# Router of two groups computed once, first rows loaded as two batches, last batch stored by tiles

## The diff under test

The router of groups 2 and 3 becomes one computation over eight tiles: only the first scaling and the last product, which read each group's own PSUM bank, stay by group. The load of group 0's rows becomes two loads of one batch each, and the first Gram matmuls wait for each batch by itself. The last batch is stored tile by tile. The order of the lists changes on all engines. The dummy activation that has ScalarE use its SiLU table moves from the end of the list into the last feed-forward part, and one `keep_tail` moves behind the last `down`.

```diff
-            load_x(0)
+            load_first(0)
+            load_first(1)
             load_shared()
             load_gate_up()
             load_x(1)
-            load_down()
+            load_ffn()
             load_x(2)
-            load_ffn()
             load_agent()
-            load_x(3)
             load_xT(0)
             load_xT(1)
             load_xT(2)
+            load_x(3)
+            load_down()
             load_xT(3)
...
-            store(7, 1)
+            store_tile(14)
+            store_tile(15)
...
             def grams(g):
-                pe.wait_ge(s[f"ld_x{g}"], 16)
+                if g:
+                    pe.wait_ge(s[f"ld_x{g}"], 16)
                 if g == 3:
                     pe.wait_ge(s["wgu_sb"], 2)
                 for i, b in enumerate(batches_of(g)):
+                    if g == 0:
+                        pe.wait_ge(s[("ld_first", "ld_second")[i]], 16)
...
             keep_warm(0)
             keep_warm(1)
+            grams(0)
+            gram_q(0)
             keep_warm(2)
-            grams(0)
-            base_prep()
-            gram_q(0)
-            keep_warm(3)
             head_scores(0)
             grams(1)
+            keep_warm(3)
+            base_prep()
             keep_warm(4)
...
+            routed_transposes(2)
+            routed_transposes(3)
+            ffn_out(2)
             key_row(1)
-            routed_transposes(3)
...
             inner_transposes(10)
-            keep_tail(0)
+            inner_transposes(11)
             down(10)
-            inner_transposes(11)
+            down(11)
...
             down(15)
+            keep_tail(0)
             keep_tail(1)
...
+            def pair_exp():
+                act.wait_ge(s["lg"], 3)
+                act.activation(le[:, 2 * QT:NT, :], ld_[:, 2 * QT:NT, :], ACT.Exp).then_inc(s["lge"], 1)
...
+            def router_scale(g):
+                dve.wait_ge(s["rs1"], g + 1)
+                dve.wait_ge(s["ld_ffn"], 16)
+                dve.wait_ge(s["hr_ps"], g + 1)
+                dve.tensor_tensor(ls[:, gt(g), :], hr(g, ER, E), per_expert(rs1[:, gt(g)]), ALU.mult).then_inc(s["ls"], 1)
+
+            def pair_router():
+                dve.wait_ge(s["ls"], 2)
+                logits(slice(2 * QT, NT))
+
+            def pair_rank():
+                dve.wait_ge(s["lg"], 3)
+                dve.wait_ge(s["consts"], 3)
+                ranks(slice(2 * QT, NT))
+
+            def pair_gates():
+                dve.wait_ge(s["lge"], 3)
+                dve.wait_ge(s["rank"], 3)
+                gates(slice(2 * QT, NT))
+                gated(2)
+                gated(3)
...
             attn_mix(3)
             rows2(0)
-            centre_values()
-            router(2)
-            router_rank(2)
             agent_dots(0)
-            router_gates(2)
             rows2(1)
             key_max(0)
-            router(3)
-            router_rank(3)
+            router_scale(2)
+            router_scale(3)
+            pair_router()
+            pair_rank()
+            pair_gates()
             agent_dots(1)
-            router_gates(3)
-            key_max(1)
             token_scores(0)
...
             inner_scales(7)
+            inner_scales(8)
             result(10)
-            inner_scales(8)
             last_norm()
```

More of the change, by code:

```diff
@@ L40, in seq_layers @@
     PAIRS = B - 1
-    STORES = 5
+    STORES = 6
     WARM = [4, 2, 2, 2, 2, 1, 1]
@@ L352, in _ @@
             constants()
+            centring()
             head_mask()
+            tie_order()
             gate_up_norm()
-            centring()
             gate_up_value()
-            tie_order()
             root1(0)
+            root1(1)
             deviation(0)
-            root1(1)
             deviation(1)
+            root1(2)
             root2(0)
-            root1(2)
+            down_norm()
             deviation(2)
@@ L368, in _ @@
             root2(2)
-            down_norm()
             root2(3)
+            input_norm(0)
             down_value()
-            input_norm(0)
+            root3(0)
             input_value(0)
@@ L394, in _ @@
             inner_norm(5)
+            root4(0)
             root4(1)
             inner_value(4)
+            inner_norm(6)
             root4(2)
-            inner_norm(6)
             inner_value(5)
@@ L633, in _ @@
             keep_warm(5)
+            gram_q(1)
+            attn_values(0)
+            head_scores(1)
             keep_warm(6)
-            attn_values(0)
-            gram_q(1)
             attn_map(0)
-            head_scores(1)
+            agent_prep()
             gram_q(2)
             attn_out(0)
-            agent_prep()
             head_scores(2)
+            attn_values(1)
             rows1(0)
-            attn_values(1)
             gate_up_prep()
+            attn_map(1)
             experts_in(0)
-            attn_map(1)
+            attn_out(1)
             grams(3)
-            attn_out(1)
+            rows1(1)
             gram_q(3)
+            experts_in(1)
+            head_scores(3)
             attn_values(2)
-            rows1(1)
-            experts_in(1)
+            ffn_base(0)
             attn_map(2)
-            head_scores(3)
+            ffn_base(1)
+            attn_out(2)
             routed_transposes(0)
-            attn_out(2)
-            ffn_base(0)
+            attn_values(3)
+            rows1(2)
             ffn_out(0)
-            rows1(2)
-            attn_values(3)
-            experts_in(2)
             attn_map(3)
             routed_transposes(1)
-            ffn_base(1)
+            attn_out(3)
             ffn_out(1)
-            attn_out(3)
+            rows1(3)
             token_grams(0)
-            rows1(3)
+            experts_in(2)
             key_row(0)
@@ L700, in _ @@
             values(1)
+            score_columns(2)
             key_column(3)
-            score_columns(2)
             value_query(3)
@@ L708, in _ @@
             gate_up(0)
+            values(2)
             score_columns(3)
-            values(2)
             score_totals(3)
@@ L723, in _ @@
             gate_up(5)
+            gate_up(6)
             down_prep()
-            gate_up(6)
             gate_up(7)
             inner_transposes(0)
+            down(0)
             inner_transposes(1)
-            down(0)
+            gate_up(8)
+            gate_up(9)
             down(1)
-            gate_up(8)
             inner_transposes(2)
-            gate_up(9)
-            down(2)
-            inner_transposes(3)
             gate_up(10)
             gate_up(11)
+            inner_transposes(3)
+            down(2)
+            down(3)
+            gate_up(12)
             inner_transposes(4)
-            down(3)
-            down(4)
-            gate_up(12)
             inner_transposes(5)
             gate_up(13)
+            down(4)
+            down(5)
+            gate_up(14)
             inner_transposes(6)
-            down(5)
+            inner_transposes(7)
+            gate_up(15)
             down(6)
-            inner_transposes(7)
-            gate_up(14)
             down(7)
             inner_transposes(8)
-            gate_up(15)
+            inner_transposes(9)
             down(8)
-            inner_transposes(9)
             down(9)
             inner_transposes(10)
-            keep_tail(0)
+            inner_transposes(11)
             down(10)
-            inner_transposes(11)
+            down(11)
             inner_transposes(12)
-            down(11)
             inner_transposes(13)
@@ L935, in _ @@
             gram_copy(2)
+            gq_copy(1)
             av_copy(0)
-            gq_copy(1)
+            heads_exp(1)
             gq_copy(2)
-            heads_exp(1)
+            agent_copy()
             y1_copy(0)
-            agent_copy()
+            av_copy(1)
             squares1(0)
-            av_copy(1)
             gate_up_copy()
             heads_exp(2)
+            y1_copy(1)
             gram_copy(3)
-            y1_copy(1)
             gq_copy(3)
             router_exp(0)
+            squares1(1)
             av_copy(2)
-            squares1(1)
-            routed_copy(0)
             heads_exp(3)
@@ L955, in _ @@
             y1_copy(2)
-            squares2(0)
+            routed_copy(0)
             av_copy(3)
             squares1(2)
+            squares2(0)
             routed_copy(1)
+            y1_copy(3)
             squares2(1)
-            y1_copy(3)
-            router_exp(2)
             squares1(3)
+            key_exp(0)
+            pair_exp()
+            down_magnitude()
+            kT_copy(0)
             routed_copy(2)
-            key_exp(0)
-            kT_copy(0)
-            router_exp(3)
+            routed_copy(3)
             squares2(2)
             key_exp(1)
-            routed_copy(3)
-            down_magnitude()
+            score_exp(0)
             kT_copy(1)
-            score_exp(0)
             squares2(3)
@@ L979, in _ @@
             sT_copy(1)
```

(131 more changed lines are left out.)

49 lines of the change are left out of this document (24 added, 25 removed).

## The program it belongs to

```python
x = L0_attn_x                                  # (8, 256, 128) float32
x = layernorm(x + L0_attn(x))                  # 16 heads over channels, softmax of 8x8 blocks of q.T k
x = layernorm(x + L0_ffn(x))                   # base + shared + routed experts
x = layernorm(x + L1_attn(x))                  # agent attention of one token per batch
x = layernorm(x + L1_ffn(x))                   # fp4-quantized gate/up (352), silu, fp4-quantized down

# the routing in L0_ffn: 6 experts of rank 16, the best 2 of each row
logits = x @ router_W.T + router_b
gate = softmax(logits)
topk_w, topk_i = top_k(gate, 2)
sparse_w = scatter of topk_w over the experts
sparse_w = sparse_w / (sum(sparse_w) + 1e-6)
routed_out = einsum('bseo,bse->bso', einsum(x, routed_A, routed_B), sparse_w)
```

## Baseline

| | before |
|---|---|
| time, median of 3 | 113.19 us |
| time of the profiled execution | 113.1 us |
| its span in the trace | 111.3 us |
| TensorE matmul busy | 100.6 us (90%) |
| VectorE busy | 89.5 us (80%) |
| ScalarE busy | 71.5 us (64%) |
| GpSimd busy | 61.2 us (55%) |
| chain that ended last, by engine | TensorE 67%, VectorE 10%, ScalarE 9%, GpSimd 6%, issue 5% |

### Its profile

How to read it: one execution, slowest core, us unless ns; L and a number is a source line. 1 busy time by engine, 2 the same in 40 slices (tenths; PEclk the granted TensorE clock), 3 DMA queues, 4 the chain that set the end, 5 groups by cost and what they waited for, 6 DMA issues and landing times.

```text
span 111.3 us, 2237 instructions
## 1 busy us (share of the span) xinstructions
PE 100.6 (90%) x664; PEld 82.7 (74%) x664; DVE 89.5 (80%) x287; ACT 71.5 (64%) x268; POOL 61.2 (55%) x97
## 2 busy tenths in 40 slices
PE   4999989999999999998889767899999999797991
PEld 4979869999998868785848433576775787586791
DVE  0375988898779889799986999979999999989620
ACT  3036479667764467234166994776498869968982
POOL 5024245050835242703438599596479989886670
DMA  3999400000000000000000000000000000202005
GB/s 54 364 331 289 184 0 6 0 6 0 0 0 6 0 0 3 6 3 0 0 0 0 0 0 0 0 9 0 0 0 0 0 0 0 94 9 94 0 21 171
DMA packets 3676, 4.59 MB, mean 41 GB/s; under 512 B 320, under 2 KB 2896, under 8 KB 3664
## 3 DMA queue, kind: packets, MB, share of 16 engines
q1 hardware_dynamic: 3376, 4.19, 11.5%
q10 hardware_dynamic: 288, 0.26, 0.9%
HBM read 3.40 MB, written 1.05 MB: 40 GB/s over the span
## 4 chain that ended last, share of the span: by engine, by line
PE 67%; DVE 10%; ACT 9%; POOL 6%; issue 5%; POOLq 1%; ACTq 0%
PE psum L619 7%; PE psum L599 6%; PE psum L594 6%; PE psum L415 5%; PE psum L525 3%; PE psum L497 3%; PE psum L459 3%; PE psum L512 3%; PE psum L612 3%; PE psum L571 3%; PE psum L533 3%; PE psum L490 2%; PE psum L504 2%; PE psum L476 2%; PE psum L483 2%
## 5 line engine op out<-in xcount | busy, mean ns | idle before, releaser
L619 PE MATMUL psum<-wdC,hT 128*128 128x128 f32 x96 | 13.8, 284 | 1.0 <-ACT hT L781 1.0
L619 PEld LDWEIGHTS psum<-wdC,hT 128*128 128x128 f32 x96 | 12.1, 191 | 3.0 <-ACT hT L781 1.8
L599 PE MATMUL psum<-wguT,xqT 128*128 128x352 f32 x32 | 12.3, 466 | 1.1 <-DVE hs_inv L1094 1.0
L334 POOL TENSOR_TENSOR h_n<-h,hs_inv 128x704 f32<-128x704 f32 (+1 forms) x8 | 10.5, 1314 | 3.8 <-DVE hs_inv L1094 3.8
L594 PE MATMUL psum<-wguT,xqT 128*128 128x352 f32 x32 | 12.3, 466 | 0.2 <-ACT xqT L781 0.2
L781 ACT ACTIVATE hT<-psum 128x384 f32<-128x384 f32 x16 | 7.7, 487 | 5.5 <-PE psum L612 5.3
L341 POOL TENSOR_TENSOR h_q<-h_c,hs_tie 128x704 f32<-128x704 f32 (+1 forms) x8 | 10.5, 1313 | 0.9 <-DVE h_c L1304 0.8
L893 ACT ACTIVATE sil<-psum,rs 128x352 f32<-128x352 f32 x16 | 8.7, 552 | 2.4 <-PE psum L599 2.3
L599 PEld LDWEIGHTS psum<-wguT,xqT 128*128 128x128 f32 x32 | 5.9, 190 | 5.2 <-DVE hs_inv L1094 2.2
L612 PE MATMUL psum<-ident,h_q 128*128 128x128 f32 x48 | 7.9, 276 | 1.0 <-DVE x L1309 0.5
L1272 DVE TENSOR_TENSOR h<-sil,psum 128x352 f32<-128x352 f32 x16 | 7.7, 510 | 0.5 <-ACT sil L893 0.5
(11 more groups left out here) (180 smaller groups left out, 290.6 us busy)
## 6 DMA issues: line engine op xcount, KB each, us to landing
x<-in_x SPq DMA_DIRECT2D x4, 256.0 KB, 5.4
x0T<-in_xT SPq DMA_DIRECT2D x4, 256.0 KB, 6.6
out<-x SPq DMA_DIRECT2D x3, 256.0 KB, 2.2
wgu<-in_w_gate_up SPq DMA_DIRECT2D x1, 384.0 KB, 4.0
wag<-in_w_agent SPq DMA_DIRECT2D x1, 256.5 KB, 5.7
out<-x SPq DMA_DIRECT2D x2, 128.0 KB, 1.7
wffn<-in_w_ffn SPq DMA_DIRECT2D x1, 182.0 KB, 5.5
wdn<-in_w_down SPq DMA_DIRECT2D x1, 176.0 KB, 5.3
```

The costliest lines, as they stand in the source:

```text
L334: pool.tensor_tensor(tiles(h_n[:, u % 2, half(u)]), tiles(h[:, u % 2, half(u)]), each_of_tiles(hs_inv[:, u % 2, half(u)], width(u)), ALU.m ...
L599: pe.matmul(U_(j)[:, 0:INNER], xqT[:, t, :], wguT[:, 1, :], start=True, stop=True).then_inc(s["gu_ps"], 1)
L619: m = pe.matmul(T_(t)[:, 3 * P:4 * P], hT[:, u % 2, j, c, :], wdC[:, c, :], start=(c == 0), stop=(c == 2))
```

## On the chip

The edit cost 1.5% of the run time.

The changed kernel takes 115.13 us (median of 4, 114.94 to 115.17), the kernel before 113.59 us beside it (113.0 to 114.14): a ratio of 1.0146 with a 95% interval of 1.0103 to 1.019. It is 1.5% slower. (Where executions of one kernel differ in the clock that TensorE was granted, the ratio is that of the ones at its highest clock.)

The account below looks back on a forecast made before the run. TensorE sets the pace first, VectorE's backlog afterwards; gains of 0.7 (router), 0.4 (start), 0.7 (tail) and 0.1 us (store) sum to 1.9, taking 113.2 to about 111.3 us; forecast 111.4, range 109.7 to 113.2.

Parts of the forecast that it names:

- VectorE gets 1.9 us back, 0.7 us of it at the end.: Router of groups 2 and 3: merging saves 2.6 us, wider instructions give back 0.7; 0.7 us counted at the end.
- Group 2 reaches its gates some 3 us later: Merged router: group 2 waits for group 3's rows, so only 0.7 us of the freed 1.9 us was counted.
- the strongest way to the other side: Merged router holds back groups 2 and 3, TensorE stalls at gated-row transposes: 2 to 3 us lost, 114.5 us; chance 0.13.
- The start gives 0.4 us.: Kernel start: a warming pair moved behind the first Gram matrix and a smaller first load gain 0.4 us.
- The tail gives 0.7 us, the store 0.1.: Kernel end: 0.67 us of warming matmuls leave the chain, last scales stop waiting: 0.7 us; half-size last store: 0.1 us.

## Review

### Why the prediction was wrong

**The main cause.** The changed kernel makes TensorE wait for the merged router. The kernel before had VectorE do group 2's router from 30.96 to 35.48 us. In the changed kernel all of it but the first scaling waits for the rows of both groups; VectorE idles for 2.00, 1.25 and 0.67 us between 30 and 36.5 us, and then has the routers of both groups to do while TensorE runs out of work. TensorE, which takes its list in order, stands still for 1.01 us at the transposes of the gated rows, and for 0.72 us more at three pieces behind them; the kernel before stands still for 0.25 us there. That the wait is a cause, and not only beside the loss, is shown by shortening it: with two instructions of 0.98 us left out of the merged router, and nothing moved, the wait of 1.01 us is gone and the changed kernel took 114.25 us instead of 115.13. That the rest of the loss lies in the middle of the kernel too is shown by the kernel with the new loads, stores, start and tail around the old middle: 113.77 us, a ratio of 1.0015 (0.9986 to 1.0044) to the kernel before. What is not separated is the remaining 0.6 us of the middle: the three small waits are there in both traces of the merged form, but no run takes them away one by one, and none separates them from the other orders that changed in the middle.

The difference in standing still, 1.48 us, is near the 1.54 us lost (115.13 against 113.59 us), but only because other terms cancel. When TensorE turns to group 2's key row, it is 2.59 us late (50.10 against 47.51 us): 0.84 us from the start, 1.48 us of standing still and some 0.3 us spread over the middle. At the end of the span 1.8 us of it are left.

**"VectorE gets 1.9 us back, 0.7 us of it at the end."** The first half was right: two single routers of 3.5 us each (36.59 to 40.51 us, less 0.42 for the agent products between) would be 7.0 us, and the merged one with both scalings and products takes about 4.95, so 2.05 us were saved. The second half was wrong, and this is the step that failed: the saving was passed on to the end, and the wait that the merge puts in front of TensorE was taken only as a discount on it. With 1.36 us of the same VectorE work left out of the kernel before, its time stayed (0.9997, 0.9958 to 1.0037), and TensorE's busy time in the three windows from 30 to 73 us moved by 0.01 us. A busy share of 85% on VectorE was read as a backlog that hands savings on. But TensorE, busy 15.49 of 16 us from 30 to 46 us, set the pace there: what VectorE saved became idle time.

**"Group 2 reaches its gates some 3 us later"** was seen, and under-sized: group 2's gated rows came at 40.85 us instead of 35.48, 5.4 us later, in part because TensorE's own product of group 2's rows with the router's weights had moved back in its list as well, by 6.2 us. The delay was taken off a gain, where it had to be set against TensorE's list: how much work has TensorE that needs neither group 2 nor group 3? The answer is in the trace, 1.01 us too little. This was named as the strongest way to the other side, at 114.5 us, 0.6 us from the measured time, and given a chance of 0.13. Its mechanism was the right one; that its number came so near is in part luck, for it took 2 to 3 us of loss against 1.2 us of gain elsewhere, and measured were about 1.5 us against none.

**"The start gives 0.4 us."** In the profiled execution TensorE is behind by 0.84 us when it comes to the transposes of group 0's first rows (16.59 against 15.75 us); in the kernel with only the two ends changed it is 0.48 us (16.23), and stays so at 42.04 against 41.56 us. The first Gram matrix did end sooner, by 0.21 us in the changed kernel and by 0.60 us in the one with only the ends changed. Its eight pieces took 0.91 us before and 1.46 and 1.06 us in these two, although the start of both is the same: TensorE's first pieces take twice as long (12 warming pieces in 2.93 us at the start, 4 in 0.45 us at 7 us, though the windows give a granted clock of 1.00 for both), and where that ends differs by execution. What turned the gain into a loss is the order behind it. From the end of the first Gram matrix to the third group's one TensorE needed 3.68 us before (6.11 to 9.79) and 4.74 us after (5.90 to 10.64). `base_prep` used to fill the wait for the copy of the first Gram matrix; now TensorE idles there for 0.47 us, and the product takes 0.41 us where TensorE has other work. And four warming pieces that ran ahead of the first Gram matrix now run behind it, for another 0.64 us.

**"The tail gives 0.7 us, the store 0.1."** From the scales of the first unit (2.3 us late) to the last rows (2.0 us late) the tail gained 0.3 us, and all of it before the group of warming matmuls that was to leave the chain: at the reduction of the seventh unit the changed kernel was 1.98 us late (94.26 against 92.28 us), and at the last rows 2.04. There the chain runs through VectorE, and neither taking the 0.67 us of warming matmuls out nor doing the last scales earlier shortened it. The end of the span follows the last rows by 113.1 - 111.19 = 1.9 us instead of 2.15, so the store by tiles gave 0.2. Start, tail and store together were forecast at 1.2 us of gain and measured at a loss of 0.1 us (by the interval, anything from a gain of 0.2 to a loss of 0.5 us).

**How large the danger was.** The merge put by itself into the kernel before took 119.77 us against 113.74. TensorE waited for 0.60, 1.36 and 0.69 us between 39.4 and 43.1 us, and then its granted clock fell from 1.00 to 0.50, that is from 2.4 to 1.2 GHz. The eight pieces of group 2's expert output take 1.16 us at full clock; they took 2.08 when groups 2 and 3 kept a router each but both ran behind group 3's rows, a form in which the clock fell at these pieces. The fall costs 3.4 us by the mean granted clock of 0.971, more than the 2.65 us of waits, and the two are about the size of the measured 6.03 us. The Trainium skill, "TensorE: Matmul & The Clock Gate", section "HAM oscillation — how this bites in real kernels", tells of a kernel whose matmul bursts have waits for data between them, and which pays a penalty for the lost clock beside the waits themselves. The trace agrees in this, with 3.4 us on top of 2.65; but the waits in that example are of some 3 to 5 us, and no stop near this fall was longer than 1.36 us. The changed kernel kept 1.00 in all of its four executions, with stops of 1.01, 0.22, 0.32 and 0.18 us there. That the shorter stops saved the clock is likely, and no run tests it by itself.

The Trainium skill, "Perfetto Trace Analysis", section "Optimization Strategy", has a rule that would have led to the right sign: find the gaps of the engine that binds and what ends them, and make those dependencies start sooner. The trace agrees: TensorE had one gap of 0.25 us between 36 and 50 us, so next to nothing could be gained there, and the merge made a dependency of TensorE start later.

### What to carry to other kernels

Where one engine is busy 97% of a stretch and takes its list in order, ask of a merge of two groups only how much later its first result comes, and whether that engine has work to fill the delay; the instructions saved on another engine count only as far as they shorten a gap of the first. Ask the same of small work that is moved: a product that fills a wait is free there and costs its length elsewhere (0.41 us here). Test the worth of saved work by leaving it out without moving anything: here this gave nothing measurable before the merge and 0.9 us after it. And when part of a hand-ordered kernel is undone, the order around it may no longer fit: undoing the merge inside the changed kernel took 118 to 125 us, while taking the whole middle of the old order took 113.77.

### What the runs showed of the hardware

TensorE's clock can turn short stops into a large loss. In the kernel before with the merge alone the granted clock fell to 0.50 behind stops of 0.60, 1.36 and 0.69 us; it stayed there for 6.8 us (twice the 3.4 us missing). With two routers in the place of the merged one, both behind group 3's rows, TensorE waits for 0.85, 1.23 and 0.69 us there, and the kernel took 119.34, 119.65, 127.93 and 130.78 us in four executions of one program, with mean granted clocks of 0.971, 0.971, 0.878 and 0.854; at 0.878 and a span of 126.1 us that is 31 us at half clock. At half clock TensorE's work takes longer while the others wait for it, and nothing in the profile shows what decides when the full clock comes back.

Nor is the edge sharp in the kernel's own terms. The kernel with only its ends changed kept 1.00 in nine executions and fell in the tenth, the profiled one, to a mean of 0.985 (windows, columns as above):

```profile
52.00:56.00 4.00, 3.26 (x24) 2.84 (x24) 3.83 (x12) 1.38 (x7) 1.10 (x2) 0.98 0.00 0
56.00:60.00 4.00, 3.86 (x13) 1.89 (x11) 2.77 (x15) 1.74 (x4) 1.55 (x2) 0.59 0.00 0
```

That execution took 114.3 us; the median of the ten is 113.77. The changed kernel without two instructions of its merged router did the same in one of ten (0.985, 115.46 us against a median of 114.25). The kernel before kept 0.999 or more in the 25 executions beside them. From 16 us on, no single stop of TensorE ahead of the falls that were profiled was longer than 1.36 us.
